# Rounded weights by casting DMA from GpSimd instead of ScalarE copies

**Trace summary.** How to read it: one execution, slowest core, us unless ns; L and a number is a source line. 1 busy time by engine, 2 the same in 40 slices (tenths; PEclk the granted TensorE clock), 3 DMA queues, 4 the chain that set the end, 5 groups by cost and what they waited for, 6 DMA issues and landing times.

```text
span 195.6 us, 3794 instructions; the slowest of 8 cores (192.4 to 195.6 us)
## 1 busy us (share of the span) xinstructions
PE 179.7 (92%) x1088; PEld 146.9 (75%) x1088; DVE 152.0 (78%) x437; ACT 128.8 (66%) x380; POOL 93.7 (48%) x129
## 2 busy tenths in 40 slices
PE   5799997999889999999999999999999689999990
PEld 5457666698676666778798689799877579999970
DVE  0055758698699969999999999999998985855573
ACT  3157526599779899999799999788651423444320
POOL 2041024705545662796579689674336613523321
PEclk9999998999999999999999999999999999999997
DMA  5999990133999950000000840091000000000000
GB/s 108 288 320 313 330 317 25 44 107 124 279 308 312 340 211 2 2 0 3 0 0 0 321 115 0 0 308 72 0 0 5 2 0 0 3 0 5 0 27 27
DMA packets 6355, 21.12 MB, mean 108 GB/s; under 512 B 704, under 2 KB 1088, under 8 KB 6336
## 3 DMA queue, kind: packets, MB, share of 16 engines
q1 hardware_dynamic: 6336, 20.89, 33.4%
HBM read 20.62 MB, written 0.26 MB: 107 GB/s over the span
## 4 chain that ended last, share of the span: by engine, by line
PE 35%; DMA 20%; POOL 17%; DVE 13%; issue 12%; ACT 1%; SPq 0%; POOLq 0%; DVEq 0%; ACTq 0%
DMA raw<-in_ug 10%; DMA raw<-in_vx 7%; POOL head_rstd L1326 7%; PE region L659 4%; POOL fsum L1344 4%; PE region L537 3%; POOL probs L1338 3%; PE turn L352 3%; DMA raw<-in_qkv 3%; PE region L565 3%; PE p_last L615 2%; DVE head_stats L1596 2%; PE cum L597 2%; PE region L673 2%; PE region L686 2%
## 5 line engine op out<-in xcount | busy, mean ns | idle before, releaser
L1326 POOL TENSOR_TENSOR head_rstd<-head_rstd,half_neg 128x4 f32<-128x4 f32 x24 | 28.5, 1188 | 2.0
L1065 ACT ACTIVATE probs<-cum,negmax 128x128 f32<-128x128 f32 x64 | 22.7, 376 | 6.3 <-DVE negmax L1642 6.3
L1338 POOL TENSOR_TENSOR probs<-probs,precip 128x512 f32<-128x512 f32 x16 | 18.3, 1145 | 17.4 <-DVE precip L1647 17.4
L1047 ACT ACTIVATE qn<-region,head_shift,head_rstd 128x128 f32<-128x128 f32 x64 | 24.0, 473 | 1.3 <-DVE head_shift L1604 1.3
L1325 POOL TENSOR_SCALAR head_rstd<-head_stats 128x4 f32<-128x4 f32 x24 | 7.0, 292 | 27.9 <-DVE head_stats L1596 27.7
L537 PEld LDWEIGHTS region<-yt,raw 128*128 128x128 f32 x128 | 16.7, 196 | 3.6 <-DMA raw<-in_ug 1.7
L537 PE MATMUL region<-yt,raw 128*128 128x128 f32 x128 | 17.5, 282 | 1.0 <-DMA raw<-in_ug 1.0
L1360 POOL TENSOR_TENSOR part<-act,weight 128x128 f32<-128x128 f32 x16 | 7.9, 499 | 17.2 <-ACT act L1110 10.2
L352 PE MATMUL turn<-ident,qn 128*128 128x128 f32 x96 | 13.9, 274 | 1.2 <-ACT qn L1047 1.2
L1596 DVE BATCH_NORM_STATS2 head_stats<-region 128x6 f32<-128x256 f32 x36 | 13.5, 419 | 0.8 <-PE region L565 0.7
L352 PEld LDWEIGHTS turn<-ident,qn 128*128 128x128 f32 x96 | 11.3, 140 | 3.6 <-ACT qn L1047 1.9
(11 more groups left out here) (227 smaller groups left out, 524.1 us busy)
## 6 DMA issues: line engine op xcount, KB each, us to landing
raw<-in_q SPq DMA_DIRECT2D x8, 512.0 KB, 9.9
raw<-in_proj SPq DMA_DIRECT2D x8, 512.0 KB, 6.8
raw<-in_ug SPq DMA_DIRECT2D x4, 512.0 KB, 14.0
raw<-in_w SPq DMA_DIRECT2D x4, 512.0 KB, 7.8
raw<-in_out SPq DMA_DIRECT2D x2, 512.0 KB, 15.2
raw<-in_k SPq DMA_DIRECT2D x2, 512.0 KB, 13.2
raw<-in_vx SPq DMA_DIRECT2D x2, 512.0 KB, 13.1
raw<-in_kx SPq DMA_DIRECT2D x2, 512.0 KB, 12.7
```

The lines of the kernel that those rows point to most:

```text
L1047: done = act.activation(qn[:, NORM[item] % QN_RING, h, :], heads[:, h, :], ACT.Identity, bias=head_shift[:, n, h:h + 1], scale=head_rstd[: ...
L1065: done = act.activation(probs[:, n % 2, h, :], p_score[:, h, :], ACT.Exp, bias=negmax[:, n % 2, h:h + 1], accum_out=psums[:, n % 2, h:h + 1])
L1326: pool.tensor_tensor(rstd, rstd, half_neg[:, 0:UNIT], ALU.pow).then_inc(rooted, 1)
L1338: pool.tensor_tensor(probs[:, n % 2], probs[:, n % 2], precip[:, n % 2, :].unsqueeze(2).to_broadcast([P, UNIT, P]), ALU.mult).then_inc(p_n ...
```

**Timings so far.**

- device time, median of 3 runs: 197.91 us (197.18 to 198.24)
- span of the profiled execution, slowest core: 195.6 us (cores: 192.4 to 195.6)
- TensorE matmul busy: 179.7 us (92%)
- VectorE busy: 152.0 us (78%)
- ScalarE busy: 128.8 us (66%)
- GpSimd busy: 93.7 us (48%)
- mean traffic: 108 GB/s over the span

**Task.**

```python
q = _fp8_linear_pertensor(ln_out, wq, wq_scale, q_in_scale).reshape(b, s, g, hpg, d)
q = _ln(q, qln_w, qln_b)
...
core = _gqa(q, k, v).reshape(b, s, nh * d)
...
xout = _gqa(qx, kx, vx).reshape(b, s, nh * d)
cat = jnp.concatenate([core, xout], axis=-1)
catq = _div_clamp_fp8(cat, proj_smooth)
return jnp.einsum('bsi,oi->bso', catq, wproj) * (proj_in_scale * proj_w_scale)
```

**Modification.** The five rounded `proj` chunks are no longer written by ScalarE. GpSimd issues for each a DMA that reads the chunk from memory a second time and casts it to the rounded type on its way into the high buffer. The subtractions wait for this DMA and for the load of the raw chunk. The issues stand at five places of GpSimd's queue; the ten copies are gone from ScalarE's.

```diff
--- before.py
+++ after.py
@@ -95,6 +95,7 @@
 NUMBER = {c: n for n, c in enumerate(CHUNKS)}
 FOLDED = ("q", "k", "v")
 SPLIT_NUMBER = {c: n for n, c in enumerate(SPLIT)}
+FOLDED_SPLIT = [c for c in SPLIT if c[0] in FOLDED]
 LATE_SLOTS = SPLIT_RING // 2
 UNIT_OF = {unit: n for n, unit in enumerate(ORDER)}
 LAST_OF = [UNIT_OF[PHASES - 1, t] for t in range(SEQS)]
@@ -239,6 +240,7 @@
 
         loaded = [sem(f"loaded{n}") for n in range(RAW_RING)]
         high_done = sem("high_done")
+        high_loaded = {at: sem(f"high_loaded{at}") for kind, at in SPLIT if kind == "proj"}
         low_done = {"dve": sem("low_done_by_vector"), "pool": sem("low_done_by_pool")}
         x_loaded, ctx_loaded, vec_loaded, stored = sems("x_loaded ctx_loaded vec_loaded stored")
         const_step, consts, vec_step, pool_step = sems("const_step consts vec_step pool_step")
@@ -311,6 +313,13 @@
             else:
                 eng.wait_ge(projected, max(PROJECTED.index((kind, at, t)) for t in range(SEQS)) + 1)
 
+        def wait_high(eng, c):
+            if c[0] == "proj":
+                eng.wait_ge(high_loaded[c[1]], 16)
+                wait_loaded(eng, c)
+            else:
+                eng.wait_ge(high_done, FOLDED_SPLIT.index(c) + 1)
+
         def split_high(act, c):
             n, s = NUMBER[c], SPLIT_NUMBER[c]
             wait_loaded(act, c)
@@ -318,11 +327,14 @@
             if s >= SPLIT_RING:
                 wait_used(act, *SPLIT[s - SPLIT_RING])
             for cols, scale in pieces(*c):
-                if scale is None:
-                    done = act.activation(split_at(0, s)[:, cols], raw[:, n % RAW_RING, cols], ACT.Copy)
-                else:
-                    done = act.activation(split_at(0, s)[:, cols], raw[:, n % RAW_RING, cols], ACT.Identity, scale=scale)
+                done = act.activation(split_at(0, s)[:, cols], raw[:, n % RAW_RING, cols], ACT.Identity, scale=scale)
             done.then_inc(high_done, 1)
+
+        def load_high(pool, at):
+
+            s = SPLIT_NUMBER["proj", at]
+            wait_used(pool, *SPLIT[s - SPLIT_RING])
+            pool.dma_start(split_at(0, s), a["proj"][at]).then_inc(high_loaded[at], 16)
 
         def piece_of(c, part):
 
@@ -1188,7 +1200,6 @@
                 head_apply(act, ("q", 4, 0))
                 keep_probs(act, 2)
                 exponent(act, 4)
-                split_high(act, ("proj", 2))
                 keep_heads(act, ("q", 2, 1))
                 head_apply(act, ("q", 7, 0))
                 keep_heads(act, ("k", 1, 1))
@@ -1197,20 +1208,16 @@
                 head_apply(act, ("q", 3, 1))
                 exponent(act, 6)
                 head_apply(act, ("q", 5, 0))
-                split_high(act, ("proj", 4))
                 keep_heads(act, ("q", 3, 1))
                 exponent(act, 7)
-                split_high(act, ("proj", 3))
                 head_apply(act, ("q", 4, 1))
                 keep_probs(act, 6)
                 exponent(act, 8)
                 keep_heads(act, ("q", 4, 1))
                 head_apply(act, ("q", 6, 0))
                 keep_heads(act, ("q", 5, 0))
-                split_high(act, ("proj", 5))
                 exponent(act, 9)
                 keep_heads(act, ("q", 6, 0))
-                split_high(act, ("proj", 6))
                 exponent(act, 10)
                 keep_heads(act, ("q", 7, 0))
                 keep_probs(act, 8)
@@ -1327,7 +1334,7 @@
 
                 def split_low(pool, c, part):
 
-                    pool.wait_ge(high_done, SPLIT_NUMBER[c] + 1)
+                    wait_high(pool, c)
                     low, rows, high, scale = piece_of(c, part)
                     if scale is not None:
                         pool_chain(pool, pool.tensor_scalar(rows, rows, scale, None, ALU.mult))
@@ -1399,24 +1406,29 @@
                 head_root(pool, ("k", 1, 1))
                 head_root(pool, ("q", 2, 1))
                 normalise(pool, 2)
+                load_high(pool, 2)
                 cat_add(pool, 0)
                 head_root(pool, ("q", 4, 0))
                 cat_add(pool, 1)
                 normalise(pool, 3)
                 head_root(pool, ("q", 7, 0))
                 normalise(pool, 4)
+                load_high(pool, 4)
                 head_root(pool, ("q", 3, 1))
                 head_root(pool, ("q", 5, 0))
                 normalise(pool, 5)
+                load_high(pool, 3)
                 cat_add(pool, 2)
                 head_root(pool, ("q", 4, 1))
                 split_low(pool, ("proj", 2), 1)
                 normalise(pool, 6)
+                load_high(pool, 5)
                 cat_add(pool, 3)
                 head_root(pool, ("q", 5, 1))
                 head_root(pool, ("q", 6, 0))
                 normalise(pool, 7)
                 normalise(pool, 8)
+                load_high(pool, 6)
                 cat_add(pool, 5)
                 head_root(pool, ("kx", 1, 1))
                 split_low(pool, ("proj", 3), 1)
@@ -1578,7 +1590,7 @@
 
                 def split_low(dve, c, part):
 
-                    dve.wait_ge(high_done, SPLIT_NUMBER[c] + 1)
+                    wait_high(dve, c)
                     low, rows, high, scale = piece_of(c, part)
                     if scale is None:
                         done = dve.tensor_tensor(low, rows, high, ALU.subtract)
```

**Outcome.** New time over old: 1.0138, so slower.

The changed kernel takes 200.3 us (median of 4 runs, 199.93 to 200.64) against 198.07 us for the kernel before, measured beside it. The ratio is 1.0138, with a 95% interval of 1.0098 to 1.0178: about 2.7 us slower. The ratio compares fast runs alone, since some runs of a program on eight cores come out some per cent slower at a lower clock; the plain medians above are 2.2 us apart.

The account below looks back on a forecast made before the run. TensorE was taken to set the pace narrowly, with no engine having much room. GpSimd's issues add 1 to 3 us, ScalarE's relief takes off 0 to 1 us: forecast 199.6 us, range 196.9 to 202.5 us.

Parts of the forecast that it names:

- the sum: Both sides of the forecast together: plus 1 to 3 us from the DMA issues, minus 0 to 1 us from ScalarE.
- Relief of ScalarE: Five pairs of copies leave ScalarE's queue, about 6 us; TensorE waited for none, so worth 0 to 1 us.
- the way to the other side: Issues cost GpSimd only tenths of a microsecond, ScalarE's earlier work closes TensorE's holes: 196.5 us; faster by over 0.5%: 0.17.
- Length of an issue: Each DMA issue holds GpSimd's queue about as long as a 128x512 operation, 1.0 to 1.2 us; together 5 to 6.
- The first two are absorbed: First two issues fall where GpSimd waits for VectorE anyway, so they cost nothing; its listed waits total 6.9 us.
- The next two meet a queue that runs some microseconds ahead of TensorE: Third and fourth issues in GpSimd's queue, which has a lead over TensorE; they may add another 1 us.
- The last issue moves the end by its whole length: Fifth issue, after GpSimd's multiplication at 113.36, precedes a gapless stretch to 121.83 and moves TensorE by 1 us.
- The transfers come in time: The DMAs' extra 2.6 MB are issued 9 us or more before the subtractions needing them, close for third and fourth.
- but narrowly: From 100 to 130 us TensorE sets the pace with little room; it can win back only about 0.4 us.

**Why the prediction was right on the sum and wrong on the way.**

The main cause of the measured 2.7 us: five DMA issues of 0.64 us each stand in GpSimd's queue, four of them where that queue and VectorE's had no room, and the loop of engines lost 2.6 us. That loss is measured over one stretch of attention, from the start of GpSimd's probability multiplication for unit 2 to that for unit 15 of the 16 units. It is shown by two kernels. With only the issues added to the kernel before, at the same places but with 4 KB each and every ScalarE copy kept, the stretch took 66.4 us, as in the changed kernel, against 63.8 before. With the full DMAs issued in GpSimd's waits instead, it took 63.8 to 64.1 us and the total was that of the kernel before (ratio 1.0006, 0.995 to 1.0062).

- The forecast was 199.6 us, a loss of 1.7 us; measured were 200.3 us, a loss of about 2.7 us by the ratio. The direction and the place of the cost, GpSimd's queue, were right. The upper end of the range, 202.5 us, lies 4.6 us above the kernel before, beyond the 3 us that the sum gives.
- Relief of ScalarE, "0 to 1 us of the end" because TensorE waited for none of the copies: right at its lower end. With the copies gone and nothing instead, the stretch took 63.8 us, unchanged. ScalarE's busy time fell by 4.8 us, less than the 6 us counted (the copies' rows in the kernel before add up to 5.96 us). This also answers the way to the other side, in which ScalarE's earlier work closes TensorE's holes: no such gain showed.
- Length of an issue, estimated at 1.0 to 1.2 us from a 128x512 operation: mis-sized. It measured 0.64 us (0.77 the first), with 512 KB and with 4 KB alike.
- "The first two are absorbed" since GpSimd waits for VectorE later: right for the second, which fell directly before a wait of 0.78 us, wrong for the first, which cost 0.76 us. This step failed. There was a wait of 1.79 us further down the queue, but between it and the issue stood an addition that VectorE depends on. The addition came 0.78 us later than its place, and beside it a VectorE subtraction lasted 1.49 instead of 0.73 us; VectorE's reciprocal came later by as much, and GpSimd's wait kept its full 1.79 us. Idle time is room only if nothing ahead of it feeds the engine that ends it.
- "The next two meet a queue that runs some microseconds ahead of TensorE", with another 1 us for them: the wrong engine was looked at, and the size was near. They cost 0.69 and 0.62 us, each in full. GpSimd's queue had no gap there from its multiplication for unit 5 to that for unit 7. Being ahead of TensorE did not help, because VectorE takes GpSimd's sums as well, and VectorE was busy 14.47 of 15 us: its wait for the sum went from 0.23 to 0.87 us after the third issue, and a small operation lasted 1.00 instead of 0.15 us after the fourth.
- The last issue moves the end by its whole length, since GpSimd's queue has no gap behind it up to two multiplications: right in the path, 0.55 of 0.64 us. Those multiplications came 3.06 us late, where the one before the issue had been 2.51 us late. VectorE became as late in the same stretch (a subtraction of 1.11 instead of 0.69 us, a rounding of 1.40 instead of 1.09), so that GpSimd's next wait kept its 1.57 us and won nothing back.
- The transfers come in time: right. They landed 3.8 us after issue (median of four), and neither VectorE nor GpSimd shows a wait for a DMA.
- In sum: four issues at 0.55 to 0.76 us each, less than was assumed for one, but four that count where the sum had at most three. The two misses partly cancelled, so that the total came out near is in part luck.

The prediction named TensorE as the engine that sets the pace, "but narrowly". The profile after speaks against it: TensorE's share of the 15 us from 100 us fell to 14.04, while VectorE's lateness grew by the full length of each step. That VectorE and GpSimd, tied by sums, reciprocals and operations that hold each other, set the pace there is a reading of these rows and was not tested by itself; that the issues' places and lengths make the loss is what the two kernels show.

**What to carry to other kernels.**

A DMA issued by GpSimd is an instruction of its queue, 0.64 us here for 128 rows, with 8 and with 1024 columns alike, so weigh it against the waits of that queue and not against the bytes. Put it directly ahead of a wait whose end doesn't depend on what stands between; the same five issues cost 2.6 us in the wrong places and at most 0.3 us in the right ones. Taking work off ScalarE, whose copies nobody waited for, brought nothing: look first at who waits for the results, and at VectorE and GpSimd as one pair when both do arithmetic.

**What the runs showed of the hardware.**

- A casting DMA of 128 rows from float32 to fp32r occupied GpSimd for 0.60 to 0.64 us, with 4 KB and with 512 KB in all; the first of an execution took 0.77 us (two kernels). The 512 KB landed 3.8 us after issue as a median, against 6.9 us for the hardware-queued loads of `proj`, which share the engines with other loads.
- Beside GpSimd's 128x512 additions, VectorE operations with two SBUF inputs were longer by 0.31 to 0.85 us than in the kernel before. Beside DMA issues two such operations kept their length (1.41 us for the two). So did two that ran beside a small 128x4 GpSimd operation; there it was GpSimd's that lasted 1.52 instead of some 1.02 us.
- From unit 2 to unit 15 eight cores agreed within 0.11 us in every kernel but one (0.30 us, the issues in the waits), while their spans scattered by 3 to 6 us. What scatters lies outside that stretch.
